# Embedding tower: one row store a unit, wrapped rows from the gathered tile, a new order of first transfers, layer 0's factors through PSUM

### What does this kernel compute?

```python
e = stack([tbl_f[ids[:, f]] for f in range(39)], axis=1)     # (1024, 39, 16) f32
z0 = einsum('bid,bjd->bdij', e, e)                            # 39*39 products
cur0 = relu(einsum('bdk,kl->bld', z0, W0))                    # (1024, 128, 16)
next_h, direct0 = split(cur0, 2, axis=1)
z1 = einsum('bid,bjd->bdij', e, next_h)                       # 39*64 products
cur1 = relu(einsum('bdk,kl->bld', z1, W1))
z = sum(concatenate([direct0, cur1], axis=1), axis=-1)        # (1024, 192)
h = concatenate([z, dense_ctx], axis=1)
h = relu(h @ W_top1 + b_top1)
h = relu(h @ W_top2 + b_top2)
y = h @ W_top3                                                # (1024, 1)
```

### Which lines change?

The rows of a unit are stored by one DMA instead of four, with the fields laid over the gathered tile in another order. For units 0, 1 and 2 the wrapped rows are stored from the gathered tile by three more DMAs, instead of being copied from DRAM to DRAM. SyncE's first transfers come in another order: `feat_rep` of unit 0 comes behind the loads of pair 1, and the first hidden stores and the first hidden load go to ScalarE's queue. `own` and `hop` are copied by ScalarE to PSUM, in the same two buffers as the hidden factors, and `own` can be loaded before the products of the unit before are made. `cur0` and `cur1` have one buffer each instead of two, and the MLP's two tiles are one. The products and matmuls of layer 0 for unit 2 move behind the second of the four steps of unit 0's layer 1. `z_hi` and `z_lo` are freed by semaphores of their own.

```diff
 STORED = FB * FG
+DIRECT_UNITS = 3
+FIRST_WRAPS = [(STORED, 0, 1, S, P), (STORED + FB - 1, 1, 5, 0, P), (STORED + 5 * FB - 1, 5, 6, 0, (ROWS - STORED - 5 * FB + 1) * S)]
...
 
+FACTORS = [("own", 0, 0), ("hop", 0, 0), ("own", 1, 0), ("hop", 1, 0)]
+for _u in range(UNITS):
+    _own, _hop = ([("own", _u + 2, 0)], [("hop", _u + 2, 0)]) if _u + 2 < UNITS else ([], [])
+    _hid = [("hid", _u, t) for t in range(TJ)]
+    FACTORS += _hid[:2] + _own + _hop + _hid[2:] if _u == 0 else _own + _hop + _hid
+FACTOR_AT = {f: k for k, f in enumerate(FACTORS)}
...
 
-        cur0 = [ps(f"cur0_{k}", [P, U]) for k in range(2)]
-        cur1 = [ps(f"cur1_{k}", [P, U]) for k in range(2)]
-        hid_ps = [ps(f"hid_ps{k}", [P, U]) for k in range(2)]
-        top_ps = ps("top_ps", [P, M1, RS])
-        out_ps = ps("out_ps", [P, M1, RS])
+        cur0 = ps("cur0", [P, U])
+        cur1 = ps("cur1", [P, U])
+        factor = [ps(f"factor{k}", [P, U]) for k in range(2)]
+        mlp_ps = ps("mlp_ps", [P, M1, RS])
...
 
             def store_x(u):
-                q = u % RU
-                sp.wait_ge(gathered[q], 16 * FG * (u // RU + 1))
-                for fb in range(FB):
-                    sp.dma_start(bass.AP(x_dram.tensor, u * X_UNIT + FG * fb * U, [[DIM, S], [U, FG], [1, DIM]]),
-                                 emb[q][fb * S:(fb + 1) * S, :, :]).then_inc(x_stored[q], 16)
+                q = u % EB
+                sp.wait_ge(gathered[q], 16 * FG * (u // EB + 1))
+                sp.dma_start(bass.AP(x_dram.tensor, u * X_UNIT, [[DIM, P], [FB * U, FG], [1, DIM]]),
+                             emb[q][:, :, :]).then_inc(x_stored[q], 16)
+                if u < DIRECT_UNITS:
+                    for row, g0, g1, p0, p1 in FIRST_WRAPS:
+                        sp.dma_start(bass.AP(x_dram.tensor, u * X_UNIT + row * U, [[DIM, p1 - p0], [FB * U, g1 - g0], [1, DIM]]),
+                                     emb[q][p0:p1, g0:g1, :]).then_inc(x_stored[q], 16)
 
             def wrap_x(u):
-                sp.wait_ge(x_stored[u % RU], 16 * FB * (u // RU + 1))
+                sp.wait_ge(x_stored[u % EB], stored(u))
                 sp.dma_start(bass.AP(x_dram.tensor, u * X_UNIT + STORED * U, [[U, ROWS - STORED], [1, U]]),
                              bass.AP(x_dram.tensor, u * X_UNIT + (STORED - FIELDS) * U, [[U, ROWS - STORED], [1, U]])
                              ).then_inc(x_wrapped[u % 2], 16)
 
+            def wait_x(u):
+                sp.wait_ge(x_stored[u % EB], stored(u))
+                if u >= DIRECT_UNITS:
+                    sp.wait_ge(x_wrapped[u % 2], wrapped(u))
+
             def load_pair(u):
+                wait_x(u)
+                if u:
+                    sp.wait_ge(factor_moved, FACTOR_AT["hop", u - 1, 0] + 1)
+                sp.dma_start(own[:], bass.AP(x_dram.tensor, u * X_UNIT, [
+                    [U, FIELDS], [0, CYC], [1, U]])).then_inc(own_in, 16)
                 if u:
                     sp.wait_ge(z0_made, 2 * u)
-                sp.wait_ge(x_wrapped[u % 2], 16 * (u // 2 + 1))
-                sp.dma_start(own[:], bass.AP(x_dram.tensor, u * X_UNIT, [
-                    [U, FIELDS], [0, CYC], [1, U]])).then_inc(pair_in, 16)
                 sp.dma_start(near[:], bass.AP(x_dram.tensor, u * X_UNIT, [
-                    [U, FIELDS], [NEAR * U, CYC], [1, NEAR * U]])).then_inc(pair_in, 16)
+                    [U, FIELDS], [NEAR * U, CYC], [1, NEAR * U]])).then_inc(near_in, 16)
                 sp.dma_start(hop[:], bass.AP(x_dram.tensor, u * X_UNIT + HOP * U, [
                     [U, FIELDS], [U, CYC], [1, U]])).then_inc(hop_in, 16)
...
                 if u >= 2:
-                    sp.wait_ge(hid_moved, TJ * (u - 1))
+                    sp.wait_ge(factor_moved, FACTOR_AT["hid", u - 2, TJ - 1] + 1)
...
 
             store_x(0)
-            wrap_x(0)
             load_pair(0)
+            store_x(1)
+            load_pair(1)
             load_feat(0)
-            store_x(1)
-            wrap_x(1)
-            load_pair(1)
-            store_hidden(0)
-            load_hidden(0)
             store_x(2)
-            wrap_x(2)
             load_pair(2)
-            store_hidden(1)
+            load_feat(1)
+            store_x(3)
+            wrap_x(3)
...
-            store_x(3)
-            wrap_x(3)
 
             for u in range(UNITS):
+                if 0 < u < UNITS - 1:
+                    load_feat(u + 1)
                 if u + 1 < UNITS:
-                    load_feat(u + 1)
                     load_hidden(u + 1)
                 if u + 3 < UNITS:
                     load_pair(u + 3)
-                if u + 4 < UNITS:
-                    store_x(u + 4)
                 if u + 2 < UNITS:
                     store_hidden(u + 2)
                 if u + 4 < UNITS:
+                    store_x(u + 4)
                     wrap_x(u + 4)
 
...
-            def move_hidden(n):
-                u, t = divmod(n, TJ)
-                if t == 0:
+            def move_factor(k):
+                kind, u, t = FACTORS[k]
+                if kind == "own":
+                    act.wait_ge(own_in, 16 * (u + 1))
+                elif kind == "hop":
+                    act.wait_ge(hop_in, 16 * (u + 1))
+                elif t == 0:
                     act.wait_ge(hid_in[u % 2], 16 * (u // 2 + 1))
-                if n >= 2:
-                    act.wait_ge(zp_made, n - 1)
-                nc.scalar.activation(hid_ps[n % 2][:], hid_rep[u % 2][:, t, :], ACT.Copy).then_inc(hid_moved, 1)
+                if k >= 2:
+                    before, v, w = FACTORS[k - 2]
+                    if before == "own":
+                        act.wait_ge(z0_made, 2 * v + 1)
+                    elif before == "hop":
+                        act.wait_ge(z0_made, 2 * v + 2)
+                    else:
+                        act.wait_ge(zp_made, TJ * v + w + 1)
+                src = {"own": own[:], "hop": hop[:], "hid": hid_rep[u % 2][:, t, :]}[kind]
+                rows = P if kind == "hid" else PAIR0
+                nc.scalar.activation(factor[k % 2][0:rows, :], src, ACT.Copy).then_inc(factor_moved, 1)
+
+            def move(*f):
+                move_factor(FACTOR_AT[f])
 
...
+            def store_hidden(u):
+                act.wait_ge(act0_done, u + 1)
+                act.dma_start(bass.AP(h_dram.tensor, u * H_UNIT, [[U, HALF], [1, U]]),
+                              act0[u % 2][HALF:, :]).then_inc(h_stored[u % 2], 16)
+
+            move("own", 0, 0)
+            move("hop", 0, 0)
             relu0(0)
-            move_hidden(0)
+            store_hidden(0)
+            move("own", 1, 0)
+            move("hop", 1, 0)
+            act.wait_ge(h_stored[0], 16)
+            act.dma_start(hid_rep[0][:], bass.AP(h_dram.tensor, 0, [
+                [TJ * U, GJ], [0, GI], [1, TJ * U]])).then_inc(hid_in[0], 16)
             relu0(1)
+            store_hidden(1)
             for u in range(UNITS):
-                move_hidden(TJ * u + 1)
+                move("hid", u, 0)
+                move("hid", u, 1)
                 round_hi(u, 0)
                 if u:
                     relu1(u - 1)
-                move_hidden(TJ * u + 2)
+                    move("hid", u, 2)
                 round_hi(u, 1)
+                if u == 0:
+                    move("own", 2, 0)
+                    move("hop", 2, 0)
+                    move("hid", 0, 2)
+                move("hid", u, 3)
                 if u + 2 < UNITS:
                     relu0(u + 2)
                 r, q = u // RU - 1, u % RU
@@ -311,11 +369,12 @@
                     mlp2(r)
                 elif r >= 0 and q == 3:
                     mlp3(r)
-                move_hidden(TJ * u + 3)
                 round_hi(u, 2)
-                if u + 1 < UNITS:
-                    move_hidden(TJ * u + 4)
+                if u + 3 < UNITS:
+                    move("own", u + 3, 0)
                 round_hi(u, 3)
+                if u + 3 < UNITS:
+                    move("hop", u + 3, 0)
...
-            def make_z0(u):
-                dve.wait_ge(pair_in, 32 * (u + 1))
+            def make_z0_near(u):
+                k = FACTOR_AT["own", u, 0]
+                dve.wait_ge(near_in, 16 * (u + 1))
+                dve.wait_ge(factor_moved, k + 1)
                 if u:
                     dve.wait_ge(cur0_done, u)
                 else:
                     dve.wait_ge(w0_folded, 1)
                 nc.vector.tensor_tensor(z0[:, 0:NEAR, :], near[:],
-                                        own[:].unsqueeze(1).broadcast_to([PAIR0, NEAR, U]), ALU.mult).then_inc(z0_made, 1)
-                dve.wait_ge(hop_in, 16 * (u + 1))
+                                        factor[k % 2][0:PAIR0, :].unsqueeze(1).broadcast_to([PAIR0, NEAR, U]), ALU.mult).then_inc(z0_made, 1)
+
+            def make_z0_far(u):
+                k = FACTOR_AT["hop", u, 0]
+                dve.wait_ge(factor_moved, k + 1)
```

(111 more changed lines are left out.)

10 lines of the change are left out of this document (5 added, 5 removed).

### What does the profiler show before the change?

How to read it: one execution, slowest core, us unless ns; L and a number is a source line. 1 busy time by engine, 2 the same in 40 slices (tenths; PEclk the granted TensorE clock), 3 DMA queues, 4 the chain that set the end, 5 groups by cost and what they waited for, 6 DMA issues and landing times.

```text
span 799.4 us, 7020 instructions
## 1 busy us (share of the span) xinstructions
PE 738.2 (92%) x2384; PEld 428.4 (54%) x2384; DVE 720.1 (90%) x515; ACT 299.9 (38%) x378; POOL 551.9 (69%) x324
## 2 busy tenths in 40 slices
PE   0632999999999999999999999999999999999997
PEld 0211555556655556556655556556655555556665
DVE  1121999999999999999999999999999999999993
ACT  1000443433434443433434444433443444333542
POOL 6777788888888888888888888888888850000000
PEclk9966899999999999999999999999999999999999
DMA  4656888888777788777777788877777778875500
GB/s 122 151 130 156 189 196 196 180 201 200 182 182 183 175 200 205 195 174 170 186 175 188 182 187 205 206 170 168 187 186 183 180 176 204 201 188 130 125 1 1
DMA packets 81352, 136.15 MB, mean 170 GB/s; under 512 B 52155, under 2 KB 58734, under 8 KB 69380
## 3 DMA queue, kind: packets, MB, share of 16 engines
q1 hardware_dynamic: 71076, 133.06, 68.5%
q0 software_dynamic: 10240, 2.64, 3.0%
HBM read 128.84 MB, written 8.20 MB: 171 GB/s over the span
## 4 chain that ended last, share of the span: by engine, by line
PE 78%; DVE 7%; DMA 7%; issue 3%; POOL 2%; SPq 2%; ACT 0%; DVEq 0%
PE cur L421 27%; PE cur L407 11%; PE cur L430 9%; PE cur L427 9%; PE cur L426 9%; PE cur L410 8%; POOL emb L149 2%; DVE zs L353 2%; DVE z_lo L368 2%; DMA near<-x_dram 2%; PE out_ps L450 2%; PE top_ps L442 2%; DMA x_dram<-emb 2%; DMA emb<-table,ids_sb 1%; DMA h_dram<-act 1%
## 5 line engine op out<-in xcount | busy, mean ns | idle before, releaser
L149 POOL DMA_INDIRECT emb<-table,ids_sb x320 | 551.7, 1724 | 100.7 <-issue 97.2
L270 ACT ACTIVATE z_hi<-zs 128x1536 fp32r<-128x1536 f32 (+1 forms) x128 | 176.7, 1380 | 302.4 <-DVE zs L353 302.1
L421 PE MATMUL cur<-zp,w_sb 128*128 128x512 f32 x576 | 268.6, 593 | 0.0
L368 DVE TENSOR_TENSOR z_lo<-zs,z_hi 128x1536 fp32r<-128x1536 f32 (+1 forms) x128 | 205.7, 1607 | 2.0 <-ACT z_hi L270 2.0
L353 DVE TENSOR_TENSOR zs<-feat_rep,hid_ps 128x1536 f32<-128x1536 f32 (+1 forms) x128 | 205.1, 1603 | 0.2 <-ACT hid_ps L278 0.2
L426 PE MATMUL cur<-z_hi,w_hi 128*128 128x512 f32 x352 | 190.2, 540 | 0.0
L360 DVE TENSOR_TENSOR zp<-feat_rep,hid_ps 128x1024 f32<-128x1024 f32 (+1 forms) x128 | 171.1, 1337 | 0.0
L421 PEld LDWEIGHTS cur<-zp,w_sb 128*128 128x128 f32 x576 | 108.6, 189 | 101.0 <-issue 90.5
L407 PE MATMUL cur<-z,w_sb 117*128 117x512 f32 x256 | 122.2, 622 | 33.7 <-DVE z L340 33.7
L427 PE MATMUL cur<-z_hi,w_lo 128*128 128x512 f32 x352 | 139.3, 396 | 0.0
L340 DVE TENSOR_TENSOR z<-near,own 117x2048 f32<-117x2048 f32 x32 | 72.8, 2275 | 46.1 <-DMA near<-x_dram 46.1
(11 more groups left out here) (24 smaller groups left out, 170.4 us busy)
## 6 DMA issues: line engine op xcount, KB each, us to landing
feat_rep<-x_dram SPq DMA_DIRECT2D x32, 1280.0 KB, 8.6
hid_rep<-h_dram SPq DMA_DIRECT2D x32, 1024.0 KB, 12.7
near<-x_dram SPq DMA_DIRECT2D x32, 936.0 KB
own<-x_dram SPq DMA_DIRECT2D x32, 234.0 KB
hop<-x_dram SPq DMA_DIRECT2D x32, 234.0 KB
emb<-table,ids_sb POOLq DMA_INDIRECT x320
h_dram<-act SPq DMA_DIRECT2D x32, 128.0 KB, 5.2
x_dram<-emb SPq DMA_DIRECT2D x128, 20.0 KB, 9.4
```

The source lines that it names most:

```text
L149: nc.gpsimd.indirect_dma_start(emb[q][:, g, :], None, table, bass.IndirectOffsetOnAxis(ids_sb[:, u * FG + g:u * FG + g + 1], 0)).then_inc( ...
L270: nc.scalar.activation(z_hi[n % HI_BUFS][:, 0:SPLIT[t], :], zs[n % ZS_BUFS][:, 0:SPLIT[t], :], ACT.Copy).then_inc(hi_made, 1)
L368: nc.vector.tensor_tensor(z_lo[n % LO_BUFS][:, 0:SPLIT[t], :], zs[n % ZS_BUFS][:, 0:SPLIT[t], :], z_hi[n % HI_BUFS][:, 0:SPLIT[t], :].bitc ...
L421: last = nc.tensor.matmul(bank[:], w1_sb[:, P_AT[t] + s, :], zp[n % ZP_BUFS][:, s, :], start=t == 0 and s == 0, stop=False)
```

### How fast was the old version?

| | before |
|---|---|
| time, median of 3 runs | 801.09 us (798.93 to 803.71) |
| profiled execution, its own time | 801.14 us |
| its span | 799.4 us |
| PE busy | 738.2 us (92%) |
| DVE busy | 720.1 us (90%) |
| ACT busy | 299.9 us (38%) |
| POOL busy | 551.9 us (69%) |
| DMA | 136.15 MB, mean 170 GB/s |

### What did the forecast say?

VectorE was taken to bound the kernel, so only the start would gain: 22 us less 4 us of owed products leaves 18, less 2 for late loads; 801 less 16 is 785 us, 776 to 794 in 8 of 10 cases.

### What happened to the run time?

New time over old: 0.9953, so close to no change.

| | before | after |
|---|---|---|
| time, median of 20 runs each | 802.41 us (797.94 to 806.08) | 798.92 us (793.16 to 804.02) |
| ratio | | 0.9953, 95% interval 0.9931 to 0.9975 |
| profiled execution, its own time | 801.14 us | 798.21 us |
| its span | 799.4 us | 796.3 us |
| PE busy | 738.2 us | 744.0 us (93%) |

The account below looks back on a forecast made before the run.

Parts of the forecast that it names:

- 4 us of products still owed: At the start: unit 2's products, 2.29 and 1.75 us, remain to be made after layer 1 begins; 22 less 4 leaves 18 us.
- The steady stretch keeps its pace: From 400 to 700 us VectorE is busy 300.00 of 300.00 us; the change takes no work from it, so no gain there.
- Layer 0's second factor from PSUM: VectorE's layer 0 products: a 1536-element product takes 1.75 us with the factor in SBUF or PSUM, so nothing is gained.
- ScalarE has room for the copies of layer 0's factors to PSUM: Steady stretch: ScalarE, busy 125.36 of 300.00 us, can take two copies a unit, which fall under VectorE's products.
- Layer 1 starts at about 59 us: Unit 0: hidden rows leave at about 42 us, return at about 59 us; layer 1 starts then instead of at 80.95 us.
- Late loads give 2 us back: At the start: loads of pairs 2 and 3 that come late cost 2 us of the 18 us gained.
- The strongest way to the other side: Shared PSUM factor buffers and single banks delay VectorE 0.7 us in each of 32 units, 22 us: about 807 us; slower at 0.04.

### Why was the prediction wrong in size?

**The forecast.** It was a time of 785 us (776 to 794), 16 us faster, from a start of layer 1 about 22 us earlier, less 4 us of products still owed, less 2 us for late loads. (Layer 0's products of a unit need `own`, `near` and `hop`, together a pair; layer 1's need `feat_rep` and `hid_rep`.) Measured were 798.92 us after and 802.41 us before, a ratio of 0.9953 (0.9931 to 0.9975).

**The steady stretch keeps its pace: right.** VectorE sets it: it was busy for 300.00 of 300.00 us both times, and it does no less work. From unit 3 on the products of layer 0 start every 22.37 us, against 22.38 before. Layer 0's second factor from PSUM bought nothing: the 1536-element product took 1.75 us with both operands in SBUF before, and 1.75 us with the factor in PSUM after. The Trainium skill, in "VectorE: DVE Perf Modes", section "Mode 2×_2P — use both read ports for one tensor", says that "fp32 `tensor_tensor` is stuck at 1×"; by that rule the place of an operand can't raise its rate, and the trace agrees.

**ScalarE has room for the copies of layer 0's factors to PSUM: right on average, wrong in one respect.** ScalarE is busy for 142.20 of 300.00 us in the steady stretch, and VectorE never waits there. But ScalarE works in order, and at the start a copy or a relu that waited for something else held the rounding behind it.

**Layer 1 starts at about 59 us: right.** It started at 59.66 us instead of 80.95, 21.3 us earlier. Of its parts, the hidden rows came back at 58.96 us, where 59 was forecast, but the products of unit 1 came 10.7 us earlier (43.26 instead of 53.95 us), where 7 to 8 us was forecast. So the mechanism was right, and that the two ends met to within a microsecond was partly luck.

**Late loads give 2 us back: the step that failed.** It was put at 2 us, without following when SyncE could issue the loads, and the waits in its place came to 13.8 us. Between the first product of layer 1 and the products of unit 3 VectorE waited for 15.76 us, against 1.95 us before: 2.75 us for pair 2, 8.86 us for a rounding that ScalarE made late, and 4.15 us for pair 3, most of it by way of a copy on ScalarE. The sum from the trace is 21.3, less 3.9 for the products of unit 2, less 13.8 for these waits, which leaves 3.6 us; the products of unit 3 started 3.3 us earlier (97.64 against 100.92 us), and everything behind them kept its distance, to 3.5 us at unit 31 (724.07 against 727.58 us).

**The main cause: the loads of pair 3, late in SyncE's queue.** VectorE began layer 1 early, but it can't enter the steady pace before `near` of unit 3, 936 KB, is there. Before, that load was issued at 85.84 us; after, at 84.67 us, hardly earlier, though the products of unit 2, which free its buffer, were made at 73.2 us and no longer at 81. In between SyncE stood still for 13.3 us, because 80 KB of rows had to land behind 2.7 MB of loads before their wrapped copy could be issued, and for 5.3 us it issued small loads for the MLP that nothing needed yet. The Trainium skill, in "DMA: Bandwidth & Descriptors", section "Queues, rings and completion order", says that on each DMA engine descriptors are consumed in ring order. The trace agrees: the store of the 80 KB, issued at 63.09 us behind four loads, took about 14 us to land. The new order had moved the front of the start and left its end where it was. With SyncE's order alone mended (rows of unit 3 first, with their wrapped rows from the gathered tile, and pair 3 ahead of the MLP's weights) the products of unit 3 started 3.9 us earlier and the kernel took 794.70 us, a ratio of 0.9901 (0.9876 to 0.9925). In the opposite test, the products of unit 2 put back ahead of layer 1, which then began 14 us later, the products of unit 3 still started at 97.66 us and the kernel took 798.00 us. With pair 3 issued as late as that, the early start of layer 1 was worth nothing. The order of the queue accounts for 3.9 us of the 13.8 by itself, and no order that was tried brought back more than 5.3 us at unit 4; what holds the rest is open, as told below.

**The wait of 8.86 us that the profile shows was worth far less than its length.** It reads as VectorE waiting for ScalarE's rounding. ScalarE was held by the relu of unit 2's layer 0, put in its order ahead of the rounding for the third step of unit 0, and that relu by TensorE. Part of it is TensorE's clock: TensorE had been idle for 3.84 us, the granted clock was at 0.50, the 1.2 GHz level, from 76 to 82 us, and the first eight passes of that layer 0 took 5.55 us, where at the 2.4 GHz level those of unit 0 had taken 3.70 us. Yet with the order of ScalarE and VectorE changed so that this wait and the next one, 3.33 us, vanished, a wait of 7.85 us for near of unit 3 took their place. The products of unit 3 started 3.5 us earlier, and the kernel took 797.22 us, 1.7 us less, within the uncertainty. A wait that is removed is only worth what the next one behind it leaves.

**What stands behind both is not settled.** With both orders mended the kernel took 793.61 us (four executions), a ratio of 0.9882 (0.9828 to 0.9937), and not the 788 us of the sum. From 76 to 94 us the DMA engines were then 0.96 to 1.04 busy at 209 to 239 GB/s; near of unit 3 was issued 10 us earlier and used 6.2 us earlier. Moving the 1024 KB of hid_rep of unit 1 behind it brought the products of unit 3 from 91.46 to 88.32 us. That fits the bandwidth of the DMA engines as the limit at unit 3; a run with fewer bytes was not made, so it is inferred from the busy share and from the wait that moved. At unit 4 less was left: its products went only from 117.66 to 115.63 us, and to 114.77 us with own copied behind the rounding. There the first mechanism is at work again. With both orders mended SyncE stood from 89.81 to 97.03 us until the rows of unit 4 had landed, the DMA engines were 0.47 busy from 94 to 100 us, and near of unit 4 was issued 4.7 us after its buffer was free; with own copied behind the rounding it was 9.4 us. Whether the queue or the bandwidth sets the start of unit 4 was not tested.

**The strongest way to the other side** was VectorE waiting 0.7 us a unit for the shared factor buffers and the single banks. It did not happen: no such wait stands in the changed kernel's steady stretch.

### What carries over to other kernels?

When a start-up is shortened, follow every transfer that the steady pace needs, up to the last one, and ask when each can be issued; the first engine to begin earlier proves nothing. In a queue that works in order, a wait for a small store behind megabytes of loads costs what those loads take, so put such waits, and loads that nothing needs yet, behind the loads that gate an engine, and look at the next unit again once the first one is mended. A long wait in the profile is an upper bound on its worth: look for the next arrival behind it before you price it.

### What did the runs show of the hardware that was not expected?

A small transfer is as slow as the queue in front of it: 80 KB took about 14 us here, beside 9.4 us as the median of the 20 KB stores before and 5.5 us as that of the 80 KB stores after.

SyncE also takes longer to issue behind a long queue. The four 20 KB row stores of a unit took it 1.85 us at the start of the kernel before (18.68 us) and 10.49 us at 87.53 us, behind the loads of pair 3. The three stores of wrapped rows took 1.69 us for unit 0 in the changed kernel and 6.40 us for unit 3 with SyncE's order mended, so that edit paid a price of its own.

TensorE's clock can take a gain back at the very end. With only SyncE's order mended the products led the changed kernel's by 3.9 us (339.84 against 343.75 us at unit 14), but the span was only 1.5 us shorter (794.8 against 796.3). The windows of the end (us, PE busy, granted clock, DMA share, GB/s), first with SyncE's order mended:

```profile
780.00:796.00 16.00, 9.26 (x46) 0.67 0.01 1
```

and then of the changed kernel:

```profile
780.00:797.00 17.00, 10.79 (x59) 1.00 0.00 1
```

In the first the granted clock was 0.67 over the last 16 us, in the second 1.00. The same sixteen small matmuls of the MLP took 3.78 us in the first and 2.05 us in the second (timelines of TensorE, in this order):

```profile
787.31 3.78 PE L519 MATMUL mlp_ps<-h,wt_sb 128*128 128x128 f32 x16 [1.23 <-ACT h L323]
790.99 2.05 PE L518 MATMUL mlp_ps<-h,wt_sb 128*128 128x128 f32 x16 [1.23 <-ACT h L322]
```

That is 1.7 of the 2.4 us that were lost. These matmuls stand behind waits; why the clock fell in one and not in the other is open.

Executions of one kernel spread more than the differences at stake: 793.16 to 804.02 us for the changed kernel. The profiled execution of the kernel with the order of ScalarE and VectorE changed, 800.9 us, shows one source: ScalarE waited 40.8 us for own between 200 and 400 us, none in the changed kernel's, and VectorE lost up to 1.55 us each time this reached it, 6.0 us in six waits (start us, us, what):

```profile
273.48 1.76 DVE L433 TENSOR_TENSOR z_lo<-zs,z_hi 128x1536 fp32r<-128x1536 f32 x1 [1.55 <-ACT z_hi L294]
```

Whether the copy of own, in ScalarE's order, is what makes other executions slow was not settled: with the copy behind the rounding in all units the times spread from 793.22 to 804.61 us all the same.
